# The feed-forward and retention stage of a four-layer network: 192 features contracted in parts of 128 and 64 rows

## What was changed

The 192 rows are contracted as 128 and 64. `turn_wide` writes features 128 to 191 to partitions 0 to 63 and again to 64 to 127 of the second part, so that two 64-row products, one on each half of the rows, stand side by side, with their outputs in different banks (`both_halves`). The first feed-forward product is cut otherwise: blocks 0 to 3 as one piece, blocks 4 and 5 as a second piece that is issued after `project_qk(b, 1)`. ScalarE's GELU follows in pieces of four and two blocks, in the same places of its order as the pieces of 2+2 and 2 before. The weights are laid out to match on the host.

```diff
             resident(n, [128, 4, L])
         resident("decayT", [TR, RH, TR])
         resident("head_mean", [128, 128])
-        resident("ffn1", [DH, 2, FF])
+        resident("ffn1", [128, FF + FF // 2])
         resident("bffn1", [128, FM])
         resident("ffn2", [128, FM, D])
-        resident("wq3", [DH, 2, RH * RQK])
-        resident("wk3", [DH, 2, RH * RQK])
-        resident("wv3", [DH, 2, RH * RV])
-        resident("wg3", [DH, 2, RH * RV])
+        resident("wq3", [128, RH * RQK])
+        resident("wk3", [128, RH * RQK])
+        resident("wqk3_rest", [128, RH * RQK])
+        resident("wv3", [128, 2, RH * RV])
+        resident("wg3", [128, RH * RV + 256])
         resident("wo3", [128, 3, D])
         resident("gnw", [128, 3])
...
         find = per_lane("find", [TR, 2, CT], I32)
-        hT = per_lane("hT", [DH, 2, CW])
+        hT_wide = per_lane("hT", [128, 2, CW])
+        hT = [x[0:DH, :, :] for x in hT_wide]
         stats = per_lane("stats", [TR, CT, 6])
         mv = per_lane("mv", [TR, CT, 2])
...
                                                   src[:, j, k * DH:(k + 1) * DH], ident[0:TR, 0:TR])
                         mm.then_inc(turned[n], 1)
 
+                    def turn_wide(n, u, src, source_made):
+                        pe.wait_ge(source_made, u + 1)
+                        for j in range(CT):
+                            t = slice(j * TR, (j + 1) * TR)
+                            pe.transpose(part(TB, 0, 128, CW)[:, t], src[:, j, 0:128], ident[0:TR, 0:TR])
+                            pe.transpose(part(TB, 1, 128, CW)[:, t], src[:, j, D - 128:D], ident[0:TR, 0:TR])
+                            mm = pe.transpose(part(TB, 1, 64, CW)[:, t], src[:, j, 128:D], ident[0:TR, 0:TR])
+                        mm.then_inc(turned[n], 1)
+
+                    def both_halves(products):
+
+                        for p, (out, w, x) in enumerate(products):
+                            mm = pe.matmul(out, w[p * 64:(p + 1) * 64, :], x[p * 64:(p + 1) * 64, :], start=False, stop=True,
+                                           skip_group_check=True)
+                        return mm
+
+                    def full(out, w, x, first):
+                        pe.matmul(out, w, x, start=first, stop=False, skip_group_check=True)
+
                     def project_qk(u, h):
                         if h == 0:
                             pe.wait_ge(hT_made[1], u + 1)
                         if u * 3 + h > 0:
                             pe.wait_ge(qk_taken, u * 3 + h)
+                        x = hT_wide[u % 2]
+                        block = lambda ab: slice(h * 256 + ab * 128, h * 256 + (ab + 1) * 128)
                         for w, bank in ((tab["wq3"], QK), (tab["wk3"], QK + 1)):
                             for ab in range(2):
-                                for k in range(2):
-                                    mm = pe.matmul(part(bank, ab, 128, CW), w[:, k, h * 256 + ab * 128:h * 256 + (ab + 1) * 128],
-                                                   hT[u % 2][:, k, :], start=(k == 0), stop=(k == 1))
+                                full(part(bank, ab, 128, CW), w[:, block(ab)], x[:, 0, :], ab == 0)
+                        for ab in range(2):
+                            w = tab["wqk3_rest"][:, block(ab)]
+                            mm = both_halves([(part(QK + p, ab, 128, CW), w, x[:, 1, :]) for p in range(2)])
                         mm.then_inc(qk_ps, 1)
 
...
 
-                    def ffn_first(u):
-                        pe.wait_ge(hT_made[0], u + 1)
-                        if u > 0:
-                            pe.wait_ge(g_made, u * 2)
-                        for q in range(3):
-                            if q == 2:
-                                pe.wait_ge(hid_made, u * 3 + 1)
-                            for m in (2 * q, 2 * q + 1):
-                                for k in range(2):
-                                    mm = pe.matmul(part(F + q % 2, m % 2, 128, CW), tab["ffn1"][:, k, m * 128:(m + 1) * 128],
-                                                   hT[u % 2][:, k, :], start=(k == 0), stop=(k == 1))
-                            mm.then_inc(hid_ps, 1)
+                    def ffn_at(m):
+
+                        return part(F + (m - 4 if m >= 4 else m // 2), m % 2 if m < 4 else 0, 128, CW)
+
+                    def ffn_first(u, pairs):
+                        x, w = hT_wide[u % 2], tab["ffn1"]
+                        if pairs[0] == 0:
+                            pe.wait_ge(hT_made[0], u + 1)
+                            if u > 0:
+                                pe.wait_ge(g_made, u * 2)
+                        else:
+                            pe.wait_ge(hid_made, u * 2 + 1)
+                        blocks = range(4) if pairs[0] == 0 else range(4, 6)
+                        for m in blocks:
+                            full(ffn_at(m), w[:, m * 128:(m + 1) * 128], x[:, 0, :], m in (0, 2, 4, 5))
+                        for r in pairs:
+                            o = FF + r * 128
+                            mm = both_halves([(ffn_at(m), w[:, o:o + 128], x[:, 1, :]) for m in ((0, 2), (1, 3), (4, 5))[r]])
+                        mm.then_inc(hid_ps, 1)
 
                     def ffn_second(u, t):
                         if real(t):
                             pe.wait_ge(var_made, t + 1)
-                        pe.wait_ge(hid_made, u * 3 + 3)
+                        pe.wait_ge(hid_made, u * 2 + 2)
                         for j in range(CT):
                             for k in range(FM):
                                 o = k * CW + j * TR
...
 
                     def gates(u):
                         pe.wait_ge(v_made, u + 1)
+                        x, w = hT_wide[u % 2], tab["wg3"]
+                        gate_at = lambda g: part(F + g // 2, g % 2, 128, CW)
                         for g in range(3):
-                            for k in range(2):
-                                mm = pe.matmul(part(F + g // 2, g % 2, 128, CW), tab["wg3"][:, k, g * 128:(g + 1) * 128],
-                                               hT[u % 2][:, k, :], start=(k == 0), stop=(k == 1))
-                            if g > 0:
-                                mm.then_inc(g_ps, 1)
+                            full(gate_at(g), w[:, g * 128:(g + 1) * 128], x[:, 0, :], g != 1)
+                        both_halves([(gate_at(g), w[:, 384:512], x[:, 1, :]) for g in (0, 2)])
+                        both_halves([(gate_at(1), w[:, 512:640], x[:, 1, :])]).then_inc(g_ps, 1)
 
                     def project_v(u):
                         pe.wait_ge(hT_made[1], u + 1)
+                        x, w = hT_wide[u % 2], tab["wv3"]
+                        v_at = lambda j: ps[0:TR, F + j, 0:RH * RV]
+                        tile = lambda k, j: x[:, k, j * TR:(j + 1) * TR]
                         for j in range(CT):
-                            for k in range(2):
-                                mm = pe.matmul(ps[0:TR, F + j, 0:RH * RV], hT[u % 2][:, k, j * TR:(j + 1) * TR],
-                                               tab["wv3"][:, k, :], start=(k == 0), stop=(k == 1))
-                        mm.then_inc(v_ps, 1)
+                            full(v_at(j), tile(0, j), w[:, 0, :], True)
+                        both_halves([(v_at(j), tile(1, j), w[:, 1, :]) for j in range(CT)]).then_inc(v_ps, 1)
 
                     def group_mean(u):
                         pe.wait_ge(sums_made, u + 1)
...
                     for s in slots:
                         f, b, t = s, s - 1, s - 2
                         if real(f):
-                            turn(0, f, X[f % 2], normed[1])
+                            turn_wide(0, f, X[f % 2], normed[1])
                         if real(b):
                             project_qk(b, 0)
                         if real(t):
                             group_mean(t)
                         if real(f):
-                            ffn_first(f)
+                            ffn_first(f, (0, 1))
                         if real(b):
                             scores(b, 0)
                         if real(t):
                             group_var(t)
                         if real(b):
                             project_qk(b, 1)
+                        if real(f):
+                            ffn_first(f, (2,))
+                        if real(b):
                             values(b, 0)
                         if real(f):
                             ffn_second(f, t)
...
                         if real(t):
                             project_out(t, f)
                         if real(f):
-                            turn(1, f, R[f % 3], normed[2])
+                            turn_wide(1, f, R[f % 3], normed[2])
                         if real(b):
                             values(b, 1)
                         if real(f):
...
                         act.activation(og[:, 0:2, :], ps[:, SO:SO + 2, HALF:HALF + CW], ACT.Copy)
```

(41 more changed lines are left out.)

## The program it belongs to

```python
# x is embedded to h of shape (32, 49, 192); seven other sublayers are left out here
h = layernorm(h + L2_attn(h))
h = layernorm(h + L2_ffn(h))     # this stage
h = layernorm(h + L3_attn(h))    # this stage
...
def L2_ffn(x):                   # 192 -> 768 -> 192
    return gelu(x @ W_in.T + b_in) @ W_out.T

def L3_attn(x):                  # 6 heads, qk of 128, v of 64
    Q, K = xpos(x @ Wq, 1.0), xpos(x @ Wk, -1.0)      # rotary, with decay
    V = (x @ Wv).reshape(B, T, 6, 64)
    scores = einsum('bihd,bjhd->bhij', Q, K) * 128 ** -0.5 * decay_mask(T)
    out = einsum('bhij,bjhv->bihv', scores, V)
    g = group_norm(out, per image and head) * gn_weight + gn_bias
    return (g * silu(x @ Wg)) @ Wo
```

## The kernel as it stood

| what | value |
|---|---|
| time, median of 3 runs | 1205.51 us (1203.58 to 1207.26) |
| the profiled execution's own time | 1212.47 us |
| its span | 1210.8 us, mean granted TensorE clock 0.888 |
| TensorE busy, whole span | 964.9 us (80%) |
| TensorE busy from 830 to 1010 us, in the middle of the stage | about 99% in each stretch of 30 us, granted clock 1.00 |
| VectorE, ScalarE, GpSimd busy, 890 to 920 us | 19.20, 12.36 and 15.95 of 30 us |
| one full slot (transpose of H at 951.12 us, and the next at 981.48 us) | 30.4 us |

### Its profile

The page is one execution under the profiler, slowest core; times in us unless marked ns, Lnnn a source line. Parts: engine busy times, 40 slices in busy tenths (PEclk is TensorE's granted clock), DMA queues, the critical chain, the costliest instruction groups (busy, mean ns, idle before and its releaser), DMA issues. The chain is left out here.

```text
span 1210.8 us, 24426 instructions
## 1 busy us (share of the span) xinstructions
PE 964.9 (80%) x8724; PEld 869.1 (72%) x8724; DVE 382.4 (32%) x955; ACT 409.8 (34%) x1037; POOL 373.7 (31%) x594
## 2 busy tenths in 40 slices
PE   5943999999998079989884986489999998538884
PEld 5942888888987068888773876378888887427774
DVE  3346010111011143544423000225666654441222
ACT  1210344444443034565532232234444432013331
POOL 0113122222222253342102211325555533223554
PEclk9975899999999577999986999679999998658998
DMA  7239588887886510000003785000000000025784
GB/s 223 86 68 241 171 271 269 274 265 259 279 269 201 140 30 20 19 19 15 12 6 121 251 250 186 11 6 6 11 11 11 11 6 6 6 89 174 216 248 125
DMA packets 50491, 147.70 MB, mean 122 GB/s; under 512 B 9802, under 2 KB 25910, under 8 KB 45112
## 3 DMA queue, kind: packets, MB, share of 16 engines
q1 hardware_dynamic: 40344, 129.20, 34.1%
q0 software_dynamic: 8736, 16.80, 4.8%
q10 hardware_dynamic: 1344, 0.78, 0.3%
HBM read 130.55 MB, written 16.20 MB: 121 GB/s over the span
## 5 line engine op out<-in xcount | busy, mean ns | idle before, releaser
L1048 PE MATMUL ps<-hid,wB 128*128 128x128 f32 x1216 | 145.8, 279 | 6.1 <-ACT hid L1102 6.0
L1048 PEld LDWEIGHTS ps<-hid,wB 128*128 128x128 f32 x1216 | 140.7, 194 | 10.7 <-ACT hid L1102 10.3
L948 PE MATMUL ps<-xT,wA 128*128 128x128 f32 x712 | 96.1, 284 | 0.0
L948 PEld LDWEIGHTS ps<-xT,wA 128*128 128x128 f32 x712 | 92.3, 201 | 0.2
L2274 POOL TENSOR_TENSOR big<-big 128x392 f32<-128x392 f32 x48 | 51.4, 1094 | 100.4 <-DVE big L2341 99.9
L1108 ACT ACTIVATE hid<-ps,wB 128x128 f32<-128x128 f32 x152 | 43.4, 369 | 108.4 <-PE ps L1048 108.4
L931 POOL COPY row_next<-row_of 128x1 int32 x50 | 9.2, 183 | 212.1 <-DMA slots_out<-yo 107.5
L918 POOL DMA_INDIRECT xin<-h_rows,row_next x50 | 49.0, 980 | 38.2 <-POOL row_next L931 37.5
L953 PE MATMUL ps<-xT,wA 64*128 64x128 f32 x712 | 60.0, 296 | 0.0
L1102 ACT ACTIVATE hid<-ps,wB 128x128 f32<-128x128 f32 x152 | 43.5, 369 | 40.5 <-DMA wB<-e_b 25.4
L1143 DVE COPY yo<-ps 128x192 f32<-128x192 f32 x38 | 13.6, 357 | 134.6 <-PE ps L1066 134.6
(11 more groups left out here) (302 smaller groups left out, 2051.5 us busy)
## 6 DMA issues: line engine op xcount, KB each, us to landing
wB<-e_b SPq DMA_DIRECT2D x38, 1028.0 KB, 6.5
wA<-e_a SPq DMA_DIRECT2D x36, 576.0 KB, 4.8
wA<-e_a SPq DMA_DIRECT2D x39, 384.0 KB, 6.4
wB<-e_b SPq DMA_DIRECT2D x16, 675.0 KB, 5.8
wB<-e_b SPq DMA_DIRECT2D x18, 576.0 KB, 5.1
wC<-e_c SPq DMA_DIRECT2D x38, 224.5 KB
slots_out<-common SPq DMA_DIRECT2D x7, 768.0 KB, 13.1
slots_out<-yo POOLq DMA_DIRECT2D x38, 96.0 KB, 4.2
```

Source lines behind the costliest of these rows:

```text
L948: pe.matmul(out_of(m), w[:, m * 128:(m + 1) * 128], x[:, 0, :], start=(m < 2), stop=False, skip_group_check=True)
L1048: mm = pe.matmul(h2_at(m), w2[:, k, m * 128:(m + 1) * 128], hid[u][:, k, :], start=(k == 0 and m == 0), stop=(k == 3), skip_group_check=True)
```

## A guess before measuring

TensorE, busy 29.66 of 30 us at full clock, was taken to bound a slot. The sum was 1205.5 + 15.6 (six delayed slots) - 3 (end slots) + 1 (lower clock) = 1219 us, range 1206 to 1235.

## Timing with the edit

The edit cost 2.9% of the run time.

| what | before | after |
|---|---|---|
| time, median of 4 runs | 1204.55 us (1200.55 to 1207.26) | 1239.24 us (1232.81 to 1246.15) |
| ratio, 95% interval | | 1.0288 (1.0238 to 1.0338) |
| the profiled execution's own time, and its span | 1212.47, 1210.8 us | 1246.15, 1244.5 us |
| one full slot (from shift to shift of VectorE) | 30.4 us | 37.2 us |

The kernel became 2.9% slower. It is slower than forecast (1219 us) and outside the range (1206 to 1235).

The account below looks back on a forecast made before the run.

Parts of the forecast that it names:

- The work that TensorE is spared does not arrive: Middle of the stage: 27 us less TensorE work over seven slots, not expected to arrive as time saved.
- The chain: last GELU, ScalarE's norm of the next unit, VectorE's shift, the rotation of heads 1, and what stands behind it: In a slot, the last GELU starts at 11.6 us instead of 7.5; shift and rotation come 3.5 us later.
- The delay costs 2.6 us per slot, 15.6 us over six slots, and the ends win 3: Shift and rotation 3.5 us later, about 1.0 won back: 2.6 per slot, +15.6 over six; end slots perhaps -3 us.
- The gaps lower the clock for part of the time, +1 us: TensorE then has gaps, and its clock may be lower for part of the time, adding 1 us.
- A pair of 64-row products side by side costs one full product: TensorE: twelve 64-row instructions side by side took 1.26 us, twelve of 128 rows 2.56; four 96-row products become three.
- The change saves TensorE 3.8 us of work per slot: Per slot: 3.2 us from feed-forward and queries/keys, about 1.1 from values and gates, less 0.5 for four added transposes.

## Afterwards

### Why the direction was right and the size wrong

The forecast was 1219 us, 13.5 us more than the 1205.5 that it started from; measured were 1239.24 us, 34.7 us more than the 1204.55 of before. The main cause of the outcome is the place of feed-forward blocks 4 and 5 behind the second queries/keys product. With these blocks moved back to directly behind scores 0, and all 128/64 products kept, the kernel took 1208.23 us, ratio to before 0.9997 (0.9954 to 1.0041); the change as it is took 1239.24 us, ratio 1.0288. With the order alone, on 96-row products, it took 1271.32 us, ratio 1.0461 (by its two quickest runs of four, 1256.88 and 1265.56 us). Nearly half of the loss in the five middle slots of the stage, 14.2 of 31.7 us, comes by the lower clock behind the gaps that this order opens, and that is what the forecast missed.

Point by point:

- *The work that TensorE is spared does not arrive.* Right. The stage had been bound by TensorE at 29.66 of 30 us; after the change it is bound by a chain through the other engines.
- *The chain: last GELU, ScalarE's norm of the next unit, VectorE's shift, the rotation of heads 1, and what stands behind it.* Right, and shown by itself: with only that norm put ahead of the last GELU, TensorE's order untouched, the shift's wait fell from 6.79 to 0.66 us and the kernel took 1210.17 us, ratio 1.0042.
- *The delay costs 2.6 us per slot, 15.6 us over six slots, and the ends win 3.* Somewhat too small. With the gaps filled by products that nobody reads the clock stayed at 1.00, and the five middle slots of the stage, from shift to shift, took 17.5 us more than before, 3.5 per slot. There the last GELU started 12.5 us after the slot's first turn, not 11.6, so that VectorE's shift came 4.2 us later than before, not 3.5, and only 0.6 us of that was won back by the slot's end, not 1.0. The slots at the ends won 3.6 us in the change.
- *The gaps lower the clock for part of the time, +1 us.* This is the step that failed. It was named and given almost no price. In the change the clock fell behind nine of the ten gaps in these five slots, two gaps per slot: in one full slot the queries/keys products behind them took 4.0 and 3.8 us instead of 2.4, and that slot 37.2 us instead of the 34.0 that it takes with the gaps filled. Over the five middle slots that is 14.2 us of 31.7. The first of these products lies inside the delaying chain, between scores 0 and the last GELU, and so lengthens the very wait that makes the second gap: the last GELU started 14.1 us after the slot's first turn, against 12.5 with the gaps filled and 7.5 before.
- *A pair of 64-row products side by side costs one full product.* Too low by a sixth to a fifth, because the price was read across a change of the clock. It came from the experts stage, where six products of 128 rows took 2.56 us and the three pairs behind them 1.26. The granted clock was 0.50 in the first stretch and 0.69 in the second; ten microseconds later in the same trace both stand at 1.00, and take 1.43 and 0.87 us, so that a pair costs 1.21 times a full product:

```profile
1093.49:1096.05 2.56, 2.56 (x14) 2.34 (x13) 0.00 (x0) 0.64 (x2) 1.87 (x2) 0.50 0.14 38
1096.05:1097.31 1.26, 1.26 (x14) 1.14 (x15) 0.00 (x0) 0.00 (x0) 0.00 (x0) 0.69 0.26 78
...
1102.82:1104.25 1.43, 1.43 (x15) 1.31 (x13) 0.93 (x3) 1.00 (x3) 0.00 (x0) 1.00 0.80 319
1104.25:1105.12 0.87, 0.87 (x14) 0.75 (x13) 0.00 (x0) 0.00 (x0) 0.54 (x2) 1.00 1.08 280
```

- *The change saves TensorE 3.8 us of work per slot.* It saves about half. At the full clock with 196 columns a pair took 0.435 us and a 128-row product 0.375, where a 96-row product took 0.35, so four 96-row products of 1.41 us became 1.19 us, not 1.05. Added up from the timelines of before and of the kernel with the blocks moved back, queries/keys save 1.2 us per slot, the first feed-forward product 0.4, values 0.6, gates nothing, and the turns cost 0.35 more: 1.9 us per slot.

Those 1.9 us become waits, even with the blocks moved back: TensorE then waits 1.42 us before scores 0 and 0.53 us before scores 1 for GpSimd's part of the rotation, and 0.45 us at two smaller places, where all its waits of a slot came to 0.20 us before. In the kernel before, the longer feed-forward product had filled the time until GpSimd was done (its part of the rotation ended at 960.19 us, and scores 0 began at 960.36), so what it was shortened by is idle time.

The Trainium skill, TensorE: Matmul & The Clock Gate, section "HAM oscillation — how this bites in real kernels", describes this pattern: a burst, a wait long enough for the clock to fall, and the next burst at the lower clock, over again in each round of a loop. The trace agrees with the pattern: a mean clock of 0.57 in the 4.0 us behind the first gap of a slot and of 0.66 in the 5.0 us behind the second, and the same behind nine of ten gaps.

The Trainium skill, TensorEngine Tiling (Array Packing), section "Key Properties", says that a change of tiling mode drains TensorE. A pair at 0.435 us beside a full product at 0.375 would fit that; no run here separates it from the second load of weights that a pair needs.

Left open: how much the 128/64 parts are worth in the exact order of before. That was not tried; the blocks were regrouped so that the two outputs of a pair lie in different banks. Of the 33.7 us between the two profiled executions, 5.6 us lie outside the stage and stay unexplained; the runs of one kernel differ by as much among themselves (6.7 us in the four of before). Also open is why the clock stayed up behind one gap of ten.

### What to carry to other kernels

Moving a piece of work later on the bound engine also moves everything that stands behind its consumer in that consumer's fixed order, here a norm of another unit behind a GELU; follow each engine's order to the next engine before counting the work saved. Where a chain opens gaps in a TensorE that was busy throughout (here 1.42 and 0.49 us close together, and 2.65 us), price the work behind each gap at half the clock as well: here that was nearly half of the loss. Before taking a price from a row, look at the granted clock of every stretch that goes into it. And a product shortened in a place where its engine was covering another engine's wait gives nothing.

### What the runs showed of the hardware that was not expected

- Gaps of 1.42 and 0.49 us close together, with about 1 us of work between them, were followed by a stretch of 4.0 us with a mean clock of 0.57 in one slot, and by 2.4 us at 1.00 in another slot of the same execution. The same gap of 1.42 us, followed by 9.5 us without another one (blocks moved back), left the clock at 1.00. With the norm moved ahead, these two gaps still in place and the one of 2.65 us gone, two of the five intervals had a mean clock of 1.00 and 0.99 and took 31.3 us, and two had 0.97 and 0.96 and took 32.4 and 32.9.
- 11 more products per slot made the kernel faster (1226.52 against 1239.24 us; ratio to before 1.0186 against 1.0288), and the granted clock of the stage was then 1.00.
- At the full clock two 64-row products side by side cost 1.16 times one of 128 rows with 196 columns (0.435 against 0.375 us), and 1.21 times with 128 columns (0.87 us for three pairs against 1.43 us for six products).
